# Expert weights with their first row taken off, the bias as a row of the contraction

## The chip, the core and the metric

The kernel runs on one core of a Trainium2 chip. The metric is device microseconds of one execution. The engines are named as in the profile: PE is TensorE (PEld its weight loads), DVE is VectorE, ACT is ScalarE, POOL is GpSimd, SP is SyncE, which here only issues transfers. A transfer runs on up to 16 DMA engines of the core.

## What is computed

The input is x of 16 batches of 512 tokens of 128 words. One block of a network is applied: attention between two layer norms, and then a mixture of experts between two layer norms. The second half is what is touched:

```
xf     = layernorm(x)                                   # 8192 tokens, 128 words, no scale or shift
scores = softmax(xf @ gate_w + gate_b)                  # 16 experts
top_vals, top_idx = top_k(scores, 2)
h = einsum('td,edh->teh', xf, w1) + b1                  # w1: 16 x 128 x 176
g = einsum('td,edh->teh', xf, w3) + b3
a = silu(h) * g
y = einsum('teh,ehd,te->td', a, w2, cw) + cw @ b2       # only the two chosen experts count
z = silu(xf @ sw1 + sb1) * (xf @ sw3 + sb3) @ sw2 + sb2 # shared experts
x = x + layernorm(y + z)
```

## The kernel before

The kernel is written as one program per engine with semaphores between them. Attention and everything per token up to the routing run in a software pipeline over the 16 batches: `body(i)` walks a hand-written list of steps (`ORDER`, with `START` ahead of it and `DRAIN` behind it), and a step belongs to batch i plus an offset. Each engine issues its own part of the steps in that order, and an instruction that waits holds up what is queued behind it on its engine.

While routing a batch, the normalised token goes to a row of `zr` (132 words: 128 of the token, its number, its expert and two weights). POOL writes such rows with an indirect transfer (L851, 8 per batch) to the DRAM table `sorted_scratch`, sorted by expert. After the last batch DVE works out from the counts which block of 128 rows belongs to which expert; SP fills the ends of the regions (L709, 16 transfers), waits for all the scatters, and loads the first blocks (`block_in`, L727).

The expert stage then runs over 144 blocks of 128 rows, 4 to a group and 4 groups to a round. PE does per block n: `x_across` (transpose of block n+1, L1607), the up projection of block n (L1640 and L1642), `a_across` (two transposes of block n-2, L1614) and `down` of block n-3 (L1623, L1624). Up is one accumulation over two products into one PSUM tile of 352 columns, w1's and w3's side by side. The first product (L1640) adds the bias: column n of `blk_own`, a 0/1 table of 48 x 144 that says which expert owns which block, picks from `bias_rows`, which holds the two biases of the 16 experts as three bf16 parts. The second (L1642) is the token times `w13_sb` of the block's expert. ACT copies the transposes out and does the tanh, DVE does the gate (L1349, L1354) and the weighted output (L1324), and POOL scatters each block to `token_scratch` (L907). A last stage reads that back per batch, adds and normalises.

What stands around the edited parts:

- At the start SP loads b1 and b3 (L601, L602). DVE makes the three parts in `splits` (L1152 to L1158) and SP places them in `bias_rows` with three transfers (L658), which in SP's order stand ahead of the first store of the rotated q and k (`parts_scratch`, L697). SP's shuffles (L629, L633) read that store back.
- SP loads w1 and w3 at `i == B - 1` (L668, L669) into space of `qk4` that the even batches have left. In SP's order behind them come the store of x1 of batch 14 (L681), the store of a batch's shared part (L643), the load of x of the last batch for its residual (`xr`, L648), x1 of the last batch (L681), and the routing's tail.
- ACT's copy of a projection to `z` (step W, L1001) waits until x1 of the batch before is stored (`x1_out`). The residual (POOL, L889) waits for `xr_in`.
- DVE's `tails_and_blocks` (L1171 to L1183) makes the tables of blocks from two products of PE with the triangular matrices `upto` and `prior` (L1449).
- Ahead of the expert stage PE waits for `w13_in`, `w2_in` and `p_owned`, issues 6 products whose result is not used (`kept_busy`, L1408) and goes into the first block.

Of the kernel before, what the change touches and what calls it, by code (L numbers as in the profile page):

```python
# [6 lines left out]
F32 = mybir.dt.float32  # L7
BF16 = mybir.dt.bfloat16
# [6 lines left out]
P = 128  # L15
# [8 lines left out]
ROW = P + 4  # L24
# [152 lines left out]
def program(nc, x, Wq, bq, Wk, bk, Wv, bv, Wp, bp, gate_w, gate_b, w1, b1, w3, b3, w2, b2,  # L177
# [17 lines left out]
    with ctx:  # L195
# [218 lines left out]
        w13_sb = view(qk4, F32, [E, 2 * INTER])  # L414
        w2_sb = view(front, F32, [E, 2, P])[0:HALF + 1]
# [14 lines left out]
        upto = sb("upto", [E, NPART, E], BF16)  # L430
        prior = sb("prior", [E, NPART, E], BF16)
        onesb = sb("onesb", [P, P], BF16)
        bias_rows = sb("bias_rows", [P, 2 * INTER], BF16)
        blk_own = sb("blk_own", [P, NBLK], BF16)
        sb1_half = sb("sb1_half", [P, NCH])
        sb1_col = sb("sb1_col", [P, NCH])
        bias_f = view(prob[0], F32, [2 * INTER])[0:E]
        bias_rest = view(prob[1], F32, [2 * INTER])[0:E]
        bias_parts = view(prob[2], BF16, [NPART, 2 * INTER])[0:E]
# [20 lines left out]
        last_blk = sb("last_blk", [NPART * E, 2])  # L460
        past = sb("past", [NPART * E, NBLK], BF16)
# [34 lines left out]
        bias_step = sem("bias_step")  # L496
        bias_split = sem("bias_split")
        sb13_halved = sem("sb13_halved")
        bias_in = sem("bias_in")
# [28 lines left out]
        p_owned = sem("p_owned")  # L528
# [3 lines left out]
        bias_kept = sem("bias_kept")  # L532
        w13_in = sem("w13_in")
        w2_in = sem("w2_in")
# [39 lines left out]
        N_IDENT = 11  # L574
# [16 lines left out]
        def _(sp):  # L591
# [9 lines left out]
            sp.dma_start(bias_f[:, 0:INTER], b1).then_inc(bias_in, 16)  # L601
            sp.dma_start(bias_f[:, INTER:], b3).then_inc(bias_in, 16)  # L602
# [34 lines left out]
            def body(i):  # L637
# [98 lines left out]
            sp.wait_ge(heads_copied, B * NG)  # L736
# [26 lines left out]
        def _(pool):  # L763
            for m, s in ((ident, 0.0), (identb, 0.0), (maskneg, 0.0), (before, 1.0), (upto, 1.0), (prior, 1.0), (onesb, 1.0)):
# [3 lines left out]
            pool.wait_ge(ident0, 9)  # L768
            nc.gpsimd.iota(blank[:], pattern=[[TOPK * P, 2 * SPARE + ROW]], base=(TS - TOPK * P) * P, channel_multiplier=TOPK,
# [19 lines left out]
            for matrix, compare in ((upto, ALU.is_ge), (prior, ALU.is_gt)):  # L789
                nc.gpsimd.affine_select(out=matrix[:], in_=matrix[:], compare_op=compare, fill=0.0, base=0,  # L790
                                        pattern=[[0, NPART], [1, E]], channel_multiplier=-1).then_inc(ident_ready, 1)
# [15 lines left out]
            def body(i):  # L807
                for step in steps_at(i, B):
# [17 lines left out]
                    elif step.what == "rnormal":  # L826
# [3 lines left out]
                        nc.gpsimd.iota(zr[e][:, :, P:P + 1].rearrange("p t c -> p (t c)"), pattern=[[TOPK, NT]],  # L830
# [12 lines left out]
                    elif step.what == "d":  # L843
                        e = b % 2
                        if n == 0:
                            pool.wait_ge(places_ready, b + 1)
# [84 lines left out]
        def _(act):  # L931
# [4 lines left out]
            def body(i):  # L936
                if i == 0:
                    act.wait_ge(bias_kept, 16 * NPART)
# [123 lines left out]
        def _(dve):  # L1062
            nc.vector.memset(chosen[0][:, NK, :], 0.0).then_inc(carry_cleared, 1)
            for n in range(2):
                nc.vector.memset(e_aT[n][P // 2:3 * P // 4, :, :], 1.0).then_inc(ones_filled, 1)
# [6 lines left out]
            for rows in (bias_rows, blk_own, bp_rows):  # L1072
# [45 lines left out]
            def choose(b):  # L1118
# [20 lines left out]
                nc.vector.tensor_copy(zr[e][:, :, P + 1:P + 2], topi[:, :, 0:1])  # L1139
                nc.vector.tensor_copy(zr[e][:, :, P + 2:P + 3], top[:, :, 0:1])  # L1140
                nc.vector.tensor_tensor(zr[e][:, :, P + 3:P + 4], top[:, :, 1:2], top[:, :, 0:1], ALU.subtract).then_inc(row_ready, 1)
# [6 lines left out]
            def splits():  # L1148

                dve.wait_ge(bias_in, 16 * 2)  # L1150
                bs = Steps(bias_step, 3)
                bs.did(nc.vector.tensor_copy(bias_parts[:, 0, :], bias_f))  # L1152
                dve.wait_ge(bias_step, 1)
                bs.did(nc.vector.tensor_tensor(bias_rest, bias_f, bias_parts[:, 0, :], ALU.subtract))
                dve.wait_ge(bias_step, 2)
                bs.did(nc.vector.tensor_copy(bias_parts[:, 1, :], bias_rest))
                dve.wait_ge(bias_step, 3)
                nc.vector.tensor_tensor(bias_parts[:, 2, :], bias_rest, bias_parts[:, 1, :], ALU.subtract).then_inc(bias_split, 1)  # L1158
# [9 lines left out]
            def tails_and_blocks():  # L1168
# [10 lines left out]
                pstep(nc.vector.tensor_copy(last_blk[:], heads_ps[0:NPART * E, 2 * P:2 * P + 2]))  # L1179
# [520 lines left out]
```

## Time and profile before

| | us |
|---|---|
| median of three runs | 1178.4 (1176.73 to 1178.47) |
| the profiled execution | 1179.95 |
| its span in the trace | 1178.2 |
| of it: start-up, up to the first scores on PE (L1527) | 0 to 47.6 |
| attention and routing, pipelined | 47.6 to about 845 |
| routing of the last batch and the tables | about 845 to 889.6 |
| expert stage, first transpose to last product on PE | 889.6 to 1111.0 |
| sum, last layer norm and output | 1111.0 to 1178.2 |

The profile gives for each engine busy time by line and by stretch, the granted clock of PE, the busy share of the 16 DMA engines and the bytes they moved. Overlapping packets of one engine can bring the share of a stretch a little over 1. The chain of waits is followed back from the last instruction: at each step to what released it. What counts for a change is not an engine's share of the whole span, but which wait ends last at the place concerned.

### The profile page before, as it was taken

What the parts mean: (1) busy time and instruction counts of PE and PEld (TensorE: products, weight loads), DVE (VectorE), ACT (ScalarE), POOL (GpSimd) and SP (SyncE); (2) the same over time, 40 slices, a digit from 0 to 9 for tenths busy, and PEclk for the clock granted to TensorE, in tenths of its full rate; (3) what the DMA queues carried; (4) which work ended last, traced back from release to release, by engine and by line L of the source; (5) the groups of instructions that cost most, each with busy time, mean ns of one, the idle gap of its engine ahead of it and who ended that gap; (6) DMA issues with size and microseconds to landing.
All of it is one profiled execution on the core that took longest, in us unless ns stands there. A gap on an engine that the chain in (4) does not pass through costs nothing.

```text
span 1178.2 us, 26814 instructions
## 1 busy us (share of the span) xinstructions
PE 1056.0 (90%) x8471; PEld 686.3 (58%) x8471; DVE 848.5 (72%) x2290; ACT 739.4 (63%) x1617; POOL 840.3 (71%) x979
## 2 busy tenths in 40 slices
PE   4589999999999999999999999999968999999700
PEld 2346555666656656566565665655436888888500
DVE  4587888778787787878878787775334666666486
ACT  1137778677686777767777677777624555555344
POOL 5455768878888788878888776666763666666577
PEclk8579999999999999999999999999989999999955
DMA  3341431333313243132432314233223445444375
GB/s 94 118 153 46 134 89 59 116 97 114 108 61 112 77 136 109 59 114 68 134 109 69 106 59 135 84 71 106 70 88 89 127 126 159 123 126 126 106 230 179
DMA packets 104856, 126.15 MB, mean 107 GB/s; under 512 B 17613, under 2 KB 85518, under 8 KB 100110
## 3 DMA queue, kind: packets, MB, share of 16 engines
q1 hardware_dynamic: 95624, 106.24, 30.6%
q0 software_dynamic: 8704, 18.11, 4.4%
q8 instruction: 71, 1.16, 0.4%
q14 instruction: 67, 0.55, 0.1%
q10 hardware_dynamic: 390, 0.10, 0.1%
HBM read 78.06 MB, written 45.42 MB: 105 GB/s over the span
## 4 chain that ended last, share of the span: by engine, by line
PE 84%; DVE 8%; issue 2%; POOL 2%; DMA 2%; ACT 1%; SPq 1%; POOLq 0%; DVEq 0%; ACTq 0%
PE heads_ps L1499 14%; PE score L1489 13%; PE wide L1527 12%; PE wide L1642 7%; PE wide L1465 6%; PE wide L1529 5%; PE score L1477 3%; PE wide L1623 3%; PE wide L1624 3%; PE score L1614 3%; PE misc L1507 2%; PE wide L1560 2%; PE wide L1640 2%; PE wide L1567 1%; DVE mx L1296 1%
## 5 line engine op out<-in xcount | busy, mean ns | idle before, releaser
L953 ACT ACTIVATE values<-score 128x512 f32<-128x512 f32 (+1 forms) x704 | 371.4, 558 | 122.2 <-PE score L1489 112.0
L1296 DVE TENSOR_REDUCE mx<-wide 128x2 f32<-128x1024 f32 (+3 forms) x384 | 393.0, 1042 | 72.7 <-PE wide L1529 68.3
L1527 PE MATMUL wide<-qk 72*128 72x512 bf16 (+3 forms) x1024 | 246.4, 305 | 7.8 <-DVE mx L1296 4.5
L862 POOL TENSOR_SCALAR_AFFINE_SELECT values<-values 128x512 f32<-128x512 f32 x256 | 173.8, 688 | 108.6 <-ACT values L953 107.3
L1489 PE MATMUL score<-qk 75*128 75x512 bf16 (+3 forms) x1024 | 229.4, 300 | 1.6 <-ACT values L953 0.9
L907 POOL DMA_INDIRECT token_scratch<-spread,e_id x144 | 137.8, 957 | 93.5 <-issue 74.9
L1529 PE MATMUL wide<-maskneg,identb 128*128 128x128 bf16 x1024 | 198.3, 222 | 0.0
L1499 PE MATMUL heads_ps<-values 128*32 128x512 f32 (+3 forms) x2048 | 175.3, 443 | 0.0
L851 POOL DMA_INDIRECT sorted_scratch<-zr,places x128 | 127.3, 995 | 34.1 <-issue 26.2
L1527 PEld LDWEIGHTS wide<-qk 72*128 72x128 bf16 x1024 | 101.0, 99 | 79.2 <-issue 17.3
L1489 PEld LDWEIGHTS score<-qk 75*128 75x128 bf16 x1024 | 87.2, 98 | 97.6 <-ACT values L953 46.7
L1529 PEld LDWEIGHTS wide<-maskneg,identb 128*128 128x128 bf16 x1024 | 101.6, 99 | 28.7 <-issue 8.9
L1642 PE MATMUL wide<-qk,xnT 128*128 x288 | 109.6, 462 | 0.0
L1349 DVE SCALAR_TENSOR_TENSOR s_h<-s_th,wide 128x176 f32<-128x176 f32 x144 | 48.6, 338 | 70.3 <-ACT s_th L1046 70.2
L1465 PE MATMUL wide<-hT,sw_sb 128*128 128x512 f32 (+1 forms) x192 | 94.1, 614 | 1.5 <-DVE s_h L1232 1.5
L1046 ACT ACTIVATE s_th<-wide 128x176 f32<-128x176 f32 x144 | 45.7, 318 | 68.2 <-PE wide L1642 68.2
L1499 PEld LDWEIGHTS heads_ps<-values 128*32 128x32 f32 x2048 | 48.8, 109 | 60.3 <-issue 41.3
L872 POOL TENSOR_TENSOR front<-front,sin_sb 128x256 f32<-128x256 f32 x64 | 48.1, 756 | 20.2 <-DVE front L1273 20.2
L1614 PEld LDWEIGHTS score<-ident,s_th 128*88 128x88 f32 x288 | 35.1, 122 | 39.8 <-issue 24.6
L1623 PE MATMUL wide<-front,e_aT 88*128 x288 | 55.9, 275 | 0.0
L1624 PE MATMUL wide<-front,e_aT 89*128 x288 | 55.7, 274 | 0.0
L1035 ACT ACTIVATE e_aT<-score 88x256 f32<-88x256 f32 x144 | 54.8, 381 | 0.8 <-PE score L1614 0.8
(195 smaller groups left out, 1961.7 us busy)
## 6 DMA issues: line engine op xcount, KB each, us to landing
qk<-parts_scratch SPq DMA_DIRECT2D x192, 192.0 KB
parts_scratch<-spread SPq DMA_DIRECT2D x16, 768.0 KB
qk<-sorted_scratch SPq DMA_DIRECT2D x144, 66.0 KB
front<-token_scratch SPq DMA_DIRECT2D x16, 512.0 KB, 3.8
xt<-attn_x SPq DMA_DIRECT2D x16, 256.0 KB, 8.3
xr<-attn_x SPq DMA_DIRECT2D x16, 256.0 KB, 8.8
x_scratch<-z SPq DMA_DIRECT2D x16, 256.0 KB, 6.5
shared_scratch<-s_out SPq DMA_DIRECT2D x16, 256.0 KB, 8.4
```

Source lines behind the costliest of these rows:

```text
L851: nc.gpsimd.indirect_dma_start(out=sorted_d[:, :], out_offset=bass.IndirectOffsetOnAxis(ap=places[e][:, n:n + 1], axis=0), in_=zr[e][:, n ...
L862: nc.gpsimd.affine_select(out=prob[n][:, :, 0:P], in_=prob[n][:, :, 0:P], compare_op=ALU.is_ge, fill=0.0, base=0, pattern=[[0, HG], [1, P] ...
L907: nc.gpsimd.indirect_dma_start(out=token_d[:, :], out_offset=bass.IndirectOffsetOnAxis(ap=e_id[j][:, k:k + 1], axis=0), in_=e_y[j][:, k, : ...
L953: nc.scalar.activation(free_ap(prob[kb][:, hs_[0], :], [[1, N * len(hs_)]]), score[SCORE_RING.buffer(b, step)][:, 0:N * len(hs_)], ACT.Exp ...
L1296: nc.vector.tensor_reduce(mx[:, h0:h0 + len(hs_), j:j + 1], src, axis=AX.X, op=ALU.max).then_inc(p1_max, 1)
L1465: nc.tensor.matmul(unit[0:m, part, :], w[:, at:at + m], hT[:], start=True, stop=True).then_inc(done, 1)
L1489: last = nc.tensor.matmul(score[SCORE_RING.buffer(b, step)][:, k * N:(k + 1) * N], k4[e][0:SROWS, h, kb * P:(kb + 1) * P], q4[e][0:SROWS, ...
L1499: last = nc.tensor.matmul(heads_ps[32 * h4:32 * h4 + 32, n * P:T], vext[e][:, n, g * HG + h4, :], prob[n][:, h4, :], start=(n == 0), stop= ...
L1527: nc.tensor.matmul(o, q4[e][0:ROWS, h, j * P:(j + 1) * P], k4[e][0:ROWS, h, 0:L], start=True, stop=False)
L1529: last = nc.tensor.matmul(o[:, j * P:L], identb[:], maskneg[:], start=False, stop=True)
L1623: nc.tensor.matmul(o, e_aT[k % 2][0:HALF, 0, :], w2_sb[0:HALF, expert, 0, :], start=True, stop=False)
L1642: nc.tensor.matmul(o, e_xT[k % 2][:], w13_sb[:, of[BG + k], :], start=False, stop=True).then_inc(e_up, 1)
```

## The change

The normalised token sums to zero over its 128 words. So each expert's up projection is the same when the first row of its weights is taken off every row: the first row then is zero, and its place in the contraction is free. The change uses it for the bias.

- The row of a token gets a constant 1 behind its 128 words: `ROW` is 133 words, `zr`'s word 128 is set to 1 once at the start (DVE), the number, the expert and the weights move up by one. A block is transposed from word 1 to word 128, that is words 1 to 127 and the 1.
- `w13_sb` holds in partitions 0 to 126 rows 1 to 127 of w1 and w3, in partition 127 b1 and b3: four transfers at `i == B - 1` in place of two.
- At `i == B`, once attention is through, two more transfers load `w13_first`: the first row of every expert's w1 and w3, the same in all of partitions 0 to 126, by a source step of 0. It lies in `values`, the space of attention's probabilities and of `vext`.
- Ahead of the expert stage one DVE instruction subtracts it from `w13_sb` (127 x 5632 words). PE and SP's later rounds wait for it (`w13_centred`).
- The bias product, `bias_rows`, `blk_own`, `prior`, the three-part split, its two loads and three placing transfers, and two clears are gone.

```diff
-ROW = P + 4
+ROW = P + 5
...
+        w13_first = view(values, F32, [E, 2 * INTER])
...
-            sp.dma_start(bias_f[:, 0:INTER], b1).then_inc(bias_in, 16)
-            sp.dma_start(bias_f[:, INTER:], b3).then_inc(bias_in, 16)
...
-                if i == -3:
-                    sp.wait_ge(bias_split, 1)
-                    sp.wait_ge(rows_cleared, 3)
-                    for r in range(NPART):
-                        sp.dma_start(bias_rows[r * E:(r + 1) * E, :], bias_parts[:, r, :]).then_inc(bias_kept, 16)
...
                 if i == B - 1:
                     sp.wait_ge(p2_scores, (B - 1) * P2_N * NG)
-                    sp.dma_start(w13_sb[:, :, 0:INTER], w1.rearrange("e d h -> d e h")).then_inc(w13_in, 16)
-                    sp.dma_start(w13_sb[:, :, INTER:], w3.rearrange("e d h -> d e h")).then_inc(w13_in, 16)
+                    for n, (w, v) in enumerate(((w1, b1), (w3, b3))):
+                        at = slice(n * INTER, (n + 1) * INTER)
+                        sp.dma_start(w13_sb[0:P - 1, :, at], w[:, 1:, :].rearrange("e d h -> d e h")).then_inc(w13_in, 16)
+                        sp.dma_start(w13_sb[P - 1:P, :, at], v.rearrange("(o e) h -> o e h", o=1)).then_inc(w13_in, 16)
+                if i == B:
+                    sp.wait_ge(heads_copied, B * NG)
+                    for n, w in enumerate((w1, w3)):
+                        sp.dma_start(w13_first[0:P - 1, :, n * INTER:(n + 1) * INTER],
+                                     bass.AP(w.tensor, w.offset, [[0, P - 1], [P * INTER, E], [1, INTER]])).then_inc(w13_first_in, 16)
...
-            sp.wait_ge(heads_copied, B * NG)
+            sp.wait_ge(w13_centred, 1)
             for r in range(1, ROUNDS):
...
+                nc.vector.memset(zr[n][:, :, P:P + 1], 1.0).then_inc(ones_set, 1)
...
-                bs.did(nc.vector.tensor_copy(bias_parts[:, 0, :], bias_f))
...
-                nc.vector.scalar_tensor_tensor(out=blk_own[0:NPART * E, :], in0=iota_blk[0:NPART * E, :], scalar=last_blk[:, 1:2], in1=past[:],
-                                               op0=ALU.is_ge, op1=ALU.subtract).then_inc(p_owned, 1)
...
             dve.wait_ge(p_done, 4)
+            dve.wait_ge(w13_in, 64)
+            dve.wait_ge(w13_first_in, 32)
+            nc.vector.tensor_tensor(w13_sb[0:P - 1, :, :], w13_sb[0:P - 1, :, :], w13_first[0:P - 1, :, :],
+                                    ALU.subtract).then_inc(w13_centred, 1)
...
-            pe.wait_ge(w13_in, 32)
+            pe.wait_ge(w13_centred, 1)
             pe.wait_ge(w2_in, 48)
...
-                nc.tensor.transpose((heads_ps, misc)[k % 2][:, 0:P], e_x[j][:, k, 0:P], ident[:]).then_inc(e_transposed, 1)
+                nc.tensor.transpose((heads_ps, misc)[k % 2][:, 0:P], e_x[j][:, k, 1:P + 1], ident[:]).then_inc(e_transposed, 1)
...
-                    o = wide[k % 2][:, 0, 0:2 * INTER]
-                    nc.tensor.matmul(o, free_ap(blk_own[:, n:n + 1], [[0, P]]), bias_rows[:], start=True, stop=False)
                     pe.wait_ge(e_xT_ready, n + 1)
-                    nc.tensor.matmul(o, e_xT[k % 2][:], w13_sb[:, of[BG + k], :], start=False, stop=True).then_inc(e_up, 1)
+                    nc.tensor.matmul(wide[k % 2][:, 0, 0:2 * INTER], e_xT[k % 2][:], w13_sb[:, of[BG + k], :], start=True, stop=True).then_inc(e_up, 1)
```

The order in which the instructions stand shows three places. The first is one block of the expert stage on PE; before:

```order
L1614 MATMUL score<-ident,s_th 88x128 x2
L1623 ISA
L1623 MATMUL wide<-front,e_aT 128x128
L1624 ISA
L1624 MATMUL wide<-front,e_aT 128x128
L1607 MATMUL heads_ps<-ident,qk 128x128
L1640 MATMUL wide<-bias_rows,blk_own 128x352
L1642 ISA
L1642 MATMUL wide<-qk,xnT 128x352
```

And after the change, with the line numbers of the changed kernel:

```order
L1596 MATMUL score<-ident,s_th 88x128 x2
L1605 ISA
L1605 MATMUL wide<-front,e_aT 128x128
L1606 ISA
L1606 MATMUL wide<-front,e_aT 128x128
L1589 MATMUL heads_ps<-ident,qk 128x128
L1622 ISA
L1622 MATMUL wide<-qk,xnT 128x352
```

The product with `blk_own` is out, and the product with the weights follows the transpose of the next block.

The second is SP from the load of w1 on (`qk<-ffn_w` is w1 or w3 into `w13_sb`, `qk<-ffn_b` the biases, `values<-ffn_w` the first rows, `x_scratch<-z` the store of x1); the first number of a shape is the count of partitions. Before:

```order
L619 DMA qk<-mparts 1x32x128 x3
L668 DMA qk<-ffn_w 128x16x176
L669 DMA qk<-ffn_w 128x16x176
L681 DMA x_scratch<-z 128x512
L643 DMA shared_scratch<-s_out 128x512
L648 DMA xr<-attn_x 128x4x128
L681 DMA x_scratch<-z 128x512
L643 DMA shared_scratch<-s_out 128x512
L705 TENSOR_LOAD tail_row
```

After:

```order
L610 DMA qk<-mparts 1x32x128 x3
L656 DMA qk<-ffn_w 127x16x176
L657 DMA qk<-ffn_b 1x16x176
L656 DMA qk<-ffn_w 127x16x176
L657 DMA qk<-ffn_b 1x16x176
L674 DMA x_scratch<-z 128x512
L634 DMA shared_scratch<-s_out 128x512
L639 DMA xr<-attn_x 128x4x128
L661 DMA values<-ffn_w 127x16x176 x2
L674 DMA x_scratch<-z 128x512
L634 DMA shared_scratch<-s_out 128x512
L698 TENSOR_LOAD tail_row
```

The loads have 127 partitions where they had 128, and two more such loads stand between the load of `xr` and the last store of x1.

The third is DVE between the shared part of the last batch (`s_h`, `s_aT`) and the first block (`e_k`); before:

```order
L1241 TENSOR_TENSOR s_aT<-s_h,s_g 128x512
L1232 SCALAR_TENSOR_TENSOR s_h<-s_th,wide 96x512
L1241 TENSOR_TENSOR s_aT<-s_h,s_g 96x512
L1333 TENSOR_TENSOR e_k<-qk,xnT 128x4
L1349 SCALAR_TENSOR_TENSOR s_h<-s_th,wide 128x176
```

After:

```order
L1222 TENSOR_TENSOR s_aT<-s_h,s_g 128x512
L1213 SCALAR_TENSOR_TENSOR s_h<-s_th,wide 96x512
L1222 TENSOR_TENSOR s_aT<-s_h,s_g 96x512
L1301 TENSOR_TENSOR qk<-qk,values 127x5632
L1318 TENSOR_TENSOR e_k<-qk,xnT 128x4
L1334 SCALAR_TENSOR_TENSOR s_h<-s_th,wide 128x176
```

The subtraction stands behind the last gate of the shared part and ahead of everything that DVE does for the blocks.

## Rows read from the trace of the kernel before

**Rows 1.** The page: its head, and the chain of waits by engine.

```profile
span 1178.2 us, 26814 instructions
...
PE 84%; DVE 8%; issue 2%; POOL 2%; DMA 2%; ACT 1%; SPq 1%; POOLq 0%; DVEq 0%; ACTq 0%
```

**Rows 2.** Busy time by stretch: start:end, length, engines (count), PEclk, DMA share, GB/s.

```profile
850.00:870.00 20.00, 13.74 (x58) 8.03 (x56) 6.77 (x35) 5.61 (x11) 14.73 (x17) 0.83 0.14 49
870.00:890.00 20.00, 11.46 (x56) 5.82 (x55) 8.36 (x29) 5.18 (x10) 8.59 (x9) 0.91 0.37 105
...
950.00:1000.00 50.00, 50.00 (x332) 40.27 (x331) 33.10 (x132) 28.96 (x99) 31.54 (x34) 1.00 0.45 139
```

**Rows 3.** Timeline of PE in one block: start us, us, engine, line, operation.

```profile
1000.90 0.27 PE L1607 MATMUL heads_ps<-ident,qk 128*128 128x128 f32 x1
1001.01 0.31 PE L1640 MATMUL wide<-bias_rows,blk_own 128*128 128x352 bf16 x1
1001.16 0.75 PE L1642 MATMUL wide<-qk,xnT 128*128 x2
...
1002.53 0.31 PE L1640 MATMUL wide<-bias_rows,blk_own 128*128 128x352 bf16 x1
```

**Rows 4.** The line L1640: duration in ns least/median/most, first and last start.

```profile
L1640 PE MATMUL wide<-bias_rows,blk_own x144: 310/310/501, 890.4 to 1107.1; 128*128 128x352 bf16 x144
```

**Rows 5.** Timeline of POOL at the end of the expert stage.

```profile
1112.63 0.96 POOL L907 DMA_INDIRECT token_scratch<-spread,e_id  x1 [0.30 <-issue]
```

**Rows 6.** Chain of waits ahead of the expert stage: start us, us, what.

```profile
882.61 2.27 DMA sorted_scratch<-zr,places
...
885.53 0.37 SPq L727
...
889.60 0.33 PE heads_ps L1607
```

**Rows 7.** Chain of waits in the start-up.

```profile
30.86 0.64 SPq L658
...
32.88 3.91 DMA parts_scratch<-spread
...
40.45 7.04 DMA qk<-parts_scratch
```

**Rows 8.** Timeline of POOL in the start-up.

```profile
29.31 2.54 POOL L892 TENSOR_TENSOR spread<-spread 128x512 bf16<-128x512 f32 x2 [1.06 <-ACT spread L1021]
```

**Rows 9.** Timeline of SP's queue from the load of w1 on.

```profile
816.96 0.59 SPq L668 DMA_DIRECT2D qk<-ffn_w  x1
...
822.02 2.01 SPq L681 DMA_DIRECT2D x_scratch<-z  x1
...
843.50 0.38 SPq L648 DMA_DIRECT2D xr<-attn_x  x1
```

**Rows 10.** Stretches with transfers of 128 partitions (820 to 827) and of 24.

```profile
820.00:827.00 7.00, 6.70 (x40) 2.28 (x39) 1.80 (x10) 4.87 (x11) 5.46 (x9) 0.76 1.14 351
41.00:47.00 6.00, 1.09 (x4) 0.71 (x4) 0.00 (x0) 0.60 (x1) 5.65 (x7) 0.50 0.51 164
```

**Rows 11.** The page: queues of SP and of ACT (packets, MB, share); ACT's transfers.

```profile
q1 hardware_dynamic: 95624, 106.24, 30.6%
q10 hardware_dynamic: 390, 0.10, 0.1%
```

**Rows 12.** Timeline of ACT: the projection of the last batch.

```profile
848.61 0.60 ACT L1001 ACTIVATE z<-wide 128x512 f32<-128x512 f32 x1 [1.45 <-PE wide L1580]
```

**Rows 13.** Timelines of DVE (first) and POOL (two) before the expert stage.

```profile
880.78 0.69 DVE L1241 TENSOR_TENSOR s_aT<-s_h,s_g 96x512 f32<-96x512 f32 x1 [0.44 <-ACT s_g L987]
...
879.80 0.95 POOL L851 DMA_INDIRECT sorted_scratch<-zr,places  x1 [0.30 <-issue]
881.06 1.24 POOL L851 DMA_INDIRECT sorted_scratch<-zr,places  x1 [0.31 <-issue]
```

**Rows 14.** The line L1280 (DVE, two operands in SBUF), duration in ns least/median/most.

```profile
L1280 DVE TENSOR_TENSOR front<-front,cos_sb x16: 1210/1211/1644, 17.2 to 669.7; 128x1024 f32<-128x1024 f32 x16
```

More of the change, by code:

```diff
@@ L459, in program @@
         spare_b = sb("spare_b", [E, P], BF16)
-        last_blk = sb("last_blk", [NPART * E, 2])
-        past = sb("past", [NPART * E, NBLK], BF16)
+        last_blk = sb("last_blk", [E, 1])
+        past = sb("past", [E, NBLK], BF16)
         blk_f = view(xnT[0], F32, [NBLK])
@@ L527, in program @@
         p_experts = sem("p_experts")
-        p_owned = sem("p_owned")
         ones_filled = sem("ones_filled")
@@ L531, in program @@
         p_done = sem("p_done")
-        bias_kept = sem("bias_kept")
         w13_in = sem("w13_in")
+        w13_first_in = sem("w13_first_in")
+        w13_centred = sem("w13_centred")
+        ones_set = sem("ones_set")
         w2_in = sem("w2_in")
@@ L573, in program @@
         N_FW = 16 * (7 + 2 * NCH)
-        N_IDENT = 11
+        N_IDENT = 10
         GROUPS = NBLK // BG
@@ L763, in _ @@
         def _(pool):
-            for m, s in ((ident, 0.0), (identb, 0.0), (maskneg, 0.0), (before, 1.0), (upto, 1.0), (prior, 1.0), (onesb, 1.0)):
+            for m, s in ((ident, 0.0), (identb, 0.0), (maskneg, 0.0), (before, 1.0), (upto, 1.0), (onesb, 1.0)):
                 nc.gpsimd.memset(m[:], s).then_inc(ident0, 1)
@@ L788, in _ @@
                                     pattern=[[1, P]], channel_multiplier=-1).then_inc(ident_ready, 1)
-            for matrix, compare in ((upto, ALU.is_ge), (prior, ALU.is_gt)):
-                nc.gpsimd.affine_select(out=matrix[:], in_=matrix[:], compare_op=compare, fill=0.0, base=0,
-                                        pattern=[[0, NPART], [1, E]], channel_multiplier=-1).then_inc(ident_ready, 1)
+            nc.gpsimd.affine_select(out=upto[:], in_=upto[:], compare_op=ALU.is_ge, fill=0.0, base=0,
+                                    pattern=[[1, E]], channel_multiplier=-1).then_inc(ident_ready, 1)
             def inverse_deviation(out_, var, added, before, done, sums=vareps):
@@ L845, in body @@
                         if n == 0:
+                            if b == 0:
+                                pool.wait_ge(ones_set, 2)
                             pool.wait_ge(places_ready, b + 1)
@@ L1064, in _ @@
             for n in range(2):
+                nc.vector.memset(zr[n][:, :, P:P + 1], 1.0).then_inc(ones_set, 1)
+            for n in range(2):
                 nc.vector.memset(e_aT[n][P // 2:3 * P // 4, :, :], 1.0).then_inc(ones_filled, 1)
@@ L1071, in _ @@
                 nc.vector.memset(vext[n][:, :, :, HS:HS + 1], 1.0).then_inc(filled, 1)
-            for rows in (bias_rows, blk_own, bp_rows):
+            for rows in (bp_rows,):
                 nc.vector.memset(rows[:], 0.0).then_inc(rows_cleared, 1)
@@ L1447, in body @@
                         pe.wait_ge(p_done, 1)
-                        for o, w in ((heads_ps[0:NPART * E, 2 * P:2 * P + 1], upto), (heads_ps[0:NPART * E, 2 * P + 1:2 * P + 2], prior)):
-                            last = nc.tensor.matmul(o, w[:].rearrange("s r e -> s (r e)"), nblk_b[:], start=True, stop=True)
-                        last.then_inc(p_ends, 1)
+                        nc.tensor.matmul(heads_ps[0:E, 2 * P:2 * P + 1], upto[:], nblk_b[:], start=True, stop=True).then_inc(p_ends, 1)
                     elif step.what == "rows":
@@ L1455, in body @@
                         for o, w in ((score[0], onesb[0:E, :]), (score[1], spare_b[:])):
-                            last = nc.tensor.matmul(o[:, 0:NBLK], w, past[0:E, :], start=True, stop=True)
+                            last = nc.tensor.matmul(o[:, 0:NBLK], w, past[:], start=True, stop=True)
                         last.then_inc(p_experts, 1)
```

44 lines of the change are left out of this document (11 added, 33 removed).

## The prediction

> **What bounds the kernel now.** I read the chain of waits first, then the stretches, then the expert stage instruction by instruction. PE holds 84% of the chain [rows 1], and in the middle of the expert stage it is busy all the time while DVE, ACT and POOL have idle time [rows 2]. So instructions taken out of PE's row there are worth their full spacing. Ahead of that stage PE is not the bound: there the chain goes from POOL's last scatter to SP's first block load and on to the first transpose [rows 6], and in the start-up from SP's transfers through the store and the shuffles of q and k [rows 7]. So I cost the change in three places: the 144 blocks, the start-up, and the stretch from the load of w1 to the first block, 817 to 889.6 us.
>
> **The bias product, a gain.** In a block the bias product starts at 1001.01 and the next product at 1001.16, so it takes 0.15 us of PE's 1.52 us (from 1001.01 to 1002.53) [rows 3]. It stands 144 times on the path [rows 4]: 144 x 0.15 = **21.6 us**. Next late is POOL, which back to back needs 0.96 + 0.30 = 1.26 us for a block's scatter [rows 5], under the new 1.37. DVE's 33.1 us and ACT's 29.0 us in the 33 blocks of 50 us [rows 2] are 1.00 and 0.88 us a block. The full 0.15 us is kept.
>
> **The start-up, a small gain.** SP's three placing transfers start at 30.86 and the store of q and k follows at 32.88 [rows 7]. What else that store waits for, POOL's third part, is done at 29.31 + 2.54 = 31.85 [rows 8]. Without the three transfers the store leaves at about 31.95, so 0.9 us is saved (0.5 if DVE's next small operations fall into POOL's, 1.0 at most). The shuffles and PE's first scores follow this store, so it carries through.
>
> **Edits at nothing.** The table of owners and the second triangular product go from DVE and PE at 873 to 875 us, beside POOL's scatters, which end last there [rows 6]. Two clears of `zr` take the place of two others. A row of 133 words moves 0.8% more bytes; PE waits for no block after the first. No row shows a transpose that begins one word off. I take 0 for it; if it took twice its 0.11 us [rows 3], that would be 16 us lost.
>
> **The subtraction.** DVE takes 0.69 us for 512 words with two operands in SBUF [rows 13] and 1.21 us for 1024 [rows 14], so 0.52 us for each further 512: 0.69 + 10 x 0.52 = 5.9 us for 5632 words. It can begin when the last gate ends, at 881.5 [rows 13], if its four loads are there, and would end at 887.4, with the first transpose at 889.60 [rows 6]. So it is hidden, but only under that condition.
>
> **The loads, and here the change loses.** w1 and w3 were two transfers of 128 partitions x 16 pieces of 704 B. Now they are two of 127 partitions, and the first rows are two more of 127. The question is on how many DMA engines a transfer of 127 rows runs. The trace has three sorts of rows for that. While only the shuffles of 24 partitions run, the 16 engines are busy to 0.51, and to 1.14 in the loads of 128 [rows 10]. One shuffle takes 7.04 us to land and the next is issued 0.7 us later [rows 7], so several were in flight in that stretch, and they stood in line on the same half of the engines. ACT's queue has 390 packets [rows 11]. Its only transfers are two of 3 partitions x 64 pieces: 384 packets of data, and 6 more, 3 for each. If each engine closes its share with one packet, these ran on 3 engines. Counted like that, SP's queue, with 16 closing packets for 128 rows, 11 for the 88 of w2, 8 for the shuffles (whose DRAM side has 8 rows) and so on, comes to 95,624, which is its row to the packet [rows 11]. So the number of engines is the largest up to 16 that divides the rows evenly on both sides. 127 is prime: **one engine**.
>
> The Trainium skill says this outright (DMA: Bandwidth & Descriptors, section "Why a DMA increments its semaphore by 16 and not by 1"): the count is the largest up to 16 that divides both slowest dimensions, each engine used posts one increment, and "127 partitions or a `[1, 1]` scalar → 1". The queue counts of this trace agree with it; no transfer of 127 rows is in it.
>
> What one engine needs: 4 x 127 x 16 = 8128 pieces. With 16 engines saturated they moved 351 GB/s [rows 10], 21.9 for each, so 704 B in 32.1 ns; the eight of the shuffles did 164 / 8 = 20.5 GB/s each, no faster for being fewer. 8128 x 32.1 ns = **261 us**. Bounds: a piece's own time without overlap is 1.14 times as long, 36.6 ns (297 us); as much the other way is 27.6 ns (224 us).
>
> They begin at 816.96 [rows 9]. About 2 us go to start and landing (the last scatter's was 2.27 [rows 6]), and some 10 us to the engine's sixteenth of everything else: 20 x 0.14 + 20 x 0.37 = 10 us of engine time from 850 to 890 [rows 2]; I keep 5 to 15. So the last piece lands at 817 + 2 + 261 + 10 = 1090 us. What waits for it:
> - In the same engine's line, behind w1 and w3, are its shares of the x1 store and of `xr`, issued at 822.02 and 843.50 before [rows 9]. ACT's copy to `z` of the last batch, 848.61 [rows 12], waits for that store. Half of 261 us from 817 is about 950, so the routing of the last batch comes about 100 us later, near 990. That is still before 1090, so it adds nothing to the end.
> - Behind the first rows stand SP's last x1 store, the tail fills and the first blocks. From the last scatter's landing (884.9) to the first transpose (889.60) it is 4.7 us [rows 6], and the tails have to land first: the first transpose comes some 10 us after the last piece. The subtraction (5.9 us) and PE's fillers (under 2 us) end a little earlier.
>
> First transpose at about 1100 in place of 889.60: **+210 us**. Bounds: 817 + 2 + 224 + 5 + 8 = 1056 (+166) and 817 + 2 + 297 + 15 + 12 = 1143 (+253).
>
> **The sum.** 210 - 21.6 - 0.9 = **+188 us**, between 144 and 231. It is made on the profiled execution (1179.95, its span 1178.2 and 1.75 around it); the same difference on the median gives 1178.4 + 188 = **1366 us**, between 1322 and 1409.
>
> **Rivals.**
> 1. Faster: the 127 rows are spread over all the engines. For it: before, both loads landed in some 11 us, and nothing of 127 rows is in the trace. Against it: the packet counts. Then the first rows, issued behind `xr` at about 844, land by 860, and the subtraction runs at 881.5 to 887.4. It would meet POOL's last scatter, 882.61 [rows 6]. The only scatter that began inside a DVE operation with both operands in SBUF, at 881.06 inside 880.78 to 881.47, took 1.24 us where its neighbour took 0.95 [rows 13]. Held to 887.4 the last scatter ends 4.8 us later, and SP's block loads with it: 4.8 - 21.6 - 0.9 = -17.7, **1160.7 us**; not held, 1156. The Trainium skill (SBUF — State Buffer, "Who interferes with whom") has the rule that such a DVE instruction contends with a GpSimd instruction that reads SBUF. The 1.24 us row agrees with it.
> 2. Only w1 and w3 run on one engine, and the first rows, whose DRAM side repeats one row, on all. Then half the pieces, 130 us: `z` waits until about 817 + 2 + 130 + 6 = 955 in place of 848.6, +106 for all behind it, and with the 4.8: 106 + 4.8 - 22.5 = +88, **1267 us**. Against it: the source has 127 steps, of size 0 but counted.
> 3. Four transfers on four different engines. Then w1 lands after 65 us and the first rows at about 844 + 2 + 65 + 10 = 921, the first transpose at about 931, +41 - 22.5 = +19, **1197 us**. Against it: the shuffles kept to half the engines with several in flight [rows 7, 10].
>
> **How the numbers follow.** Forecast 0.82, rival 1 0.10, rival 2 0.04, rival 3 0.03, and 0.01 that gains and losses meet. A measurement of this kernel tells about 0.2%, 2.4 us, from no change. Slower: 0.82 + 0.04 + 0.03 = 0.89; faster 0.10; same 0.01. The range takes the forecast's bounds, 1320 to 1410, which leaves out the rivals, 0.18.
>
> **What would show it.** Right: in the stretch from 820 to 1080 the DMA share is about 0.07, one engine of 16, and the bytes some 22 GB/s; ACT's last `z` waits until about 950 for a transfer, DVE's subtraction for one until about 1090; the blocks stand 1.37 us apart. A share over 1 from 817 to 828 as before, and a first transpose near 890 or 895, would be rival 1. A DVE instruction of 5.9 us with a stretched scatter beside it would show the port. Blocks still 1.52 us apart would show that PE's bias product filled a wait, and blocks over 1.4 that the transpose or POOL costs more. What makes the forecast wrong by most is one engine's rate when it runs alone, of which there is no row.

## The result, and the profile after

The changed kernel takes **1364.8 us** (median, 1362.8 to 1367.1) beside 1177.2 us for the kernel before on the same chip: ratio 1.159, 95% interval 1.1577 to 1.1603. The profiled execution has a span of 1362.9 us where before it was 1178.2, 184.7 us more. Head of the page and chain of waits by engine, against [rows 1]:

```profile
span 1362.9 us, 26657 instructions
...
PE 69%; SPq 21%; DVE 5%; DMA 2%; issue 1%; POOL 1%; ACT 0%; POOLq 0%; DVEq 0%
```

SP's queue had 1% of the chain and has 21% now. The timeline of SP from the load of w1 on (start, duration in us), against [rows 9], shows where:

```profile
815.22 0.44 SPq L656 DMA_DIRECT2D qk<-ffn_w  x1
815.71 63.17 SPq L657 DMA_DIRECT2D qk<-ffn_b  x1
878.92 0.44 SPq L656 DMA_DIRECT2D qk<-ffn_w  x1
879.40 63.96 SPq L657 DMA_DIRECT2D qk<-ffn_b  x1
943.48 0.52 SPq L674 DMA_DIRECT2D x_scratch<-z  x1
...
945.01 67.96 SPq L661 DMA_DIRECT2D values<-ffn_w  x2
1013.08 64.36 SPq L674 DMA_DIRECT2D x_scratch<-z  x1
...
1079.66 8.10 SPq L702 DMA_DIRECT2D sorted_scratch<-blank  x16
1091.52 9.49 SPq L720 DMA_DIRECT2D qk<-sorted_scratch  x16
```

Each of the four transfers of 127 rows (L656 twice, L661 twice) is issued in half a microsecond, and the transfer behind it then stands at its issue for 63 to 67 us, whatever it is: one row of a bias, the second transfer of first rows (67.49 us of the line with x2), or a store of 128 partitions. The four holds are 259 us together, of which 127 stand ahead of the x1 store at 943.48. Two stretches, against [rows 10] (the last three columns are PE's granted clock, the DMA share and GB/s):

```profile
850.00:900.00 50.00, 0.00 (x0) 0.00 (x0) 0.00 (x0) 0.00 (x0) 0.00 (x0) 0.54 0.07 22
1000.00:1050.00 50.00, 0.00 (x0) 0.00 (x0) 0.00 (x0) 0.00 (x0) 0.00 (x0) 0.50 0.07 22
```

PE, DVE, ACT and POOL are idle, 0.07 of 16 DMA engines is one engine, and it moves 22 GB/s. The packets of SP's queue say the same: counted as for [rows 11], with one closing packet for each engine of a transfer, 4 x 2033 and 2 x 32 come with the new loads if each of the four runs on one engine, 4288 go, and the page has these 3908 more than before, 99,532. ACT's last copy to `z` [rows 12] and the subtraction wait for these transfers, ACT first, then DVE:

```profile
948.61 0.60 ACT L993 ACTIVATE z<-wide 128x512 f32<-128x512 f32 x1 [103.22 <-DMA x_scratch<-z]
```

```profile
1081.71 6.02 DVE L1301 TENSOR_TENSOR qk<-qk,values 127x5632 f32<-127x5632 f32 x1 [101.53 <-DMA values<-ffn_w]
```

The chain of waits into the expert stage, against [rows 6], runs through SP and not through the subtraction, which is over at 1087.73:

```profile
1013.08 64.36 SPq L674
...
1087.42 3.42 DMA sorted_scratch<-blank
...
1093.51 2.00 DMA qk<-sorted_scratch
1095.55 0.47 PE heads_ps L1589
```

In the middle of the stage the blocks stand 1.37 us apart, where [rows 3] had 1.52 (PE's timeline):

```profile
1200.75 0.76 PE L1622 MATMUL wide<-qk,xnT 128*128 x2
...
1202.12 0.76 PE L1622 MATMUL wide<-qk,xnT 128*128 x2
```

So the 184.7 us are: first product 205.8 us later (890.71 to 1096.48), from the first product to POOL's last store of tokens 20.4 us shorter (223.2 to 202.7), and the rest 0.6 us shorter.

### The profile page after: what moved, and what is told of

Same layout as the page of the kernel before. It is cut to its first block, busy times and chain, and to the rows that moved or that the text cites. A ratio compares the mean times of both kernels' runs of the same rounds, so it can differ in the third digit from the quotient of the medians.

```text
span 1362.9 us, 26657 instructions
## 1 busy us (share of the span) xinstructions
PE 1038.4 (76%) x8326; PEld 668.7 (49%) x8326; DVE 851.9 (63%) x2286; ACT 739.1 (54%) x1617; POOL 839.4 (62%) x977
## 4 chain that ended last, share of the span: by engine, by line
PE 69%; SPq 21%; DVE 5%; DMA 2%; issue 1%; POOL 1%; ACT 0%; POOLq 0%; DVEq 0%
PE heads_ps L1482 11%; PE wide L1510 11%; PE score L1472 10%; SPq L657 9%; PE wide L1622 6%; PE wide L1448 5%; SPq L661 5%; SPq L674 5%; PE wide L1512 4%; PE score L1460 3%; PE wide L1605 2%; PE wide L1606 2%; PE score L1596 2%; PE misc L1490 2%; PE wide L1543 2%; DVE mx L1277 1%
## 5 line engine op out<-in xcount | busy, mean ns | idle before, releaser
L1448 PEld LDWEIGHTS wide<-hT,sw_sb 128*128 128x128 f32 (+1 forms) x192 | 33.1, 187 | 131.0 <-ACT z L993 101.6
L1393 PE MATMUL heads_ps<-onesb 128*128 128x512 bf16 x31 | 10.4, 495 | 110.5 <-DVE qk L1301 103.3
L984 ACT ACTIVATE s_out<-score 128x512 f32<-128x512 f32 x16 | 9.6, 598 | 137.3 <-DMA shared_scratch<-s_out 103.7
L1086 DVE BATCH_NORM_STATS2 st<-z 128x6 f32<-128x128 f32 x64 | 14.0, 281 | 111.9 <-ACT z L993 111.9
L788 POOL TENSOR_SCALAR vareps<-mv 128x4 f32<-128x4 f32 x32 | 7.7, 241 | 111.6 <-DVE mv L1090 111.1
```

What stands on the lines that cost most here:

```text
L1448: nc.tensor.matmul(unit[0:m, part, :], w[:, at:at + m], hT[:], start=True, stop=True).then_inc(done, 1)
```

## The experiments

Three theories of the loss were to be told apart: one engine for 127 rows; something in the source of the first rows or in the number of pieces; and something else of the change, such as the freed row or the subtraction.

**All four transfers cut into 112 and 15 rows.**

```
-  sp.dma_start(w13_sb[0:P - 1, :, at], w[:, 1:, :]...)
+  for lo, hi in ((0, 112), (112, P - 1)):
+      sp.dma_start(w13_sb[lo:hi, :, at], w[:, lo + 1:hi + 1, :]...)
   (the same cut for w13_first)
```

> The changed kernel, with each of the four transfers of 127 rows cut into one of 112 rows and one of 15. Nothing else differs. Theory (a transfer runs on as many engines as the largest number up to 16 that divides its rows, so 127 rows run on one, 112 on sixteen, 15 on fifteen): the loss goes altogether. DMA share over 1 for some 4 to 6 us behind 815, the first rows landed by about 862, DVE's subtraction of 5.9 us at about 881.5. Then either POOL's last scatter is held by the subtraction (its ports in SBUF), which gives 1160, or it is not, 1155: both are before's 1178.4 less 21.6 for the bias product and 1.5 for the start-up, the first with 4.8 us added. Rival (the loss comes from the size-0 step of the source of the first rows, or from the number of pieces, not from the number of engines): the time stays at 1300 to 1365.

1165.6 us, ratio 0.9875 (0.9839 to 0.9911): the whole loss is gone, with the same bytes in the same pieces of 704 B. In the stretch of w1 and w3 the share is over 1:

```profile
816.00:824.00 8.00, 7.22 (x47) 2.28 (x44) 1.85 (x11) 5.49 (x12) 6.18 (x9) 0.72 1.06 219
```

It is 5.6 us over the expected 1160, which has 4.8 us for a held scatter in it. POOL's timeline shows that hold:

```profile
880.46 0.96 POOL L847 DMA_INDIRECT sorted_scratch<-zr,places  x1 [0.30 <-issue]
881.73 6.80 POOL L847 DMA_INDIRECT sorted_scratch<-zr,places  x1 [0.31 <-issue]
888.84 0.96 POOL L847 DMA_INDIRECT sorted_scratch<-zr,places  x1 [0.30 <-issue]
```

DVE's subtraction ran from 881.68 to 887.69. The scatter that began 0.05 us behind it ended 0.84 us after it, so it was held for all of the subtraction, 5.84 us, and it was the last but one, not the last. From its start to the first product it is 14.94 us for 9.65 before, 0.5 us more than expected. The rest lies elsewhere in the profile: the scatter starts 0.7 us later than before where the start-up's gain should have brought it 1.5 us forward, and from the first product to POOL's last store of tokens it takes 203.3 us where 201.6 was expected. Why the scatter comes so late is open.

**Each pair alone.** In one run only the first rows are cut, in the next only w1 and w3.

> The changed kernel, with only the two transfers of the first rows cut into 112 and 15 rows; w1 and w3 still come in 127 rows each. Theory (each transfer of 127 rows holds SP for 63 us, and what stands behind it in SP's program with it): SP is held from 815 to 944, ACT's copy to z for the last batch waits until about 948.6 as in the changed kernel, so everything behind it is 100 us late; the first rows are then there by 960 and the first transpose comes at about 990. Sum: 1178.4 + 100 - 23.1 = 1255, or 1260 if a scatter is held by the subtraction. Rival (only the number of pieces on the one engine counts, the z store not): half of the pieces, first transpose about 130 us before the 1095.6 of the changed kernel, 1235. Rival (the size-0 step of the first rows is the cause): 1156 to 1160.

> The changed kernel, with only w1 and w3 cut into 112 and 15 rows; the first rows still come in two transfers of 127. Theory (SP is held 2 x 64 to 66 us by them): they are issued at about 844, SP comes free at about 976 and only then issues the last store of x1, the tail fills and the first blocks, which took 18 us in the changed kernel: first transpose at about 994, 104 us late, 1178.4 + 104 - 23.1 = 1260. The routing of the last batch is not late (z copied near 848). The losses of the two pairs, 100 and 104, would then add up to the changed kernel's 206. Rival (the two pairs are late for one common reason, such as the 127 partitions on the SBUF side): both halves give nothing, or each gives the whole loss back.

Measured: 1265.2 us, ratio 1.0725 (1.0692 to 1.0757), with w1 and w3 left in 127 rows, and 1258.7 us, ratio 1.0683 (1.0647 to 1.0719), with the first rows left. The first is 5 us over the expected 1260, as the first experiment was over its own, and its last scatter is held too (6.67 us). Over the first experiment the two are 99.6 and 93.1 us, together 192.7, where the changed kernel is 199.2 over it. So the pairs nearly add up; 6.5 us are left. The held scatter doesn't explain them, since neither the second of the two nor the changed kernel has one. Between these two kernels the first rows' issue moves from 840.44 to 945.01, 104.6 us, 5 more than w1 and w3 cost alone; the two holds behind it are 2.4 us longer. `z` is copied at 950.13 in the one and at 844.60 in the other. In the other SP's timeline has the first rows and the store behind them:

```profile
840.44 65.59 SPq L662 DMA_DIRECT2D values<-ffn_w  x2
906.14 64.36 SPq L675 DMA_DIRECT2D x_scratch<-z  x1
```

The size-0 step of the source makes no difference: its 127 steps count as the 127 rows of w1 do.

**The kernel before, with nothing but 127 rows.**

```
-  sp.dma_start(w13_sb[:, :, 0:INTER], w1.rearrange("e d h -> d e h"))
+  for lo, hi in ((0, P - 1), (P - 1, P)):
+      sp.dma_start(w13_sb[lo:hi, :, at], w[:, lo:hi, :].rearrange("e d h -> d e h"))
   (w3 likewise)
```

> The kernel before, in which w1 and w3 each come as a transfer of 127 rows and one of the last row, in place of one of 128. Nothing else of the change is in it. Theory (one engine, 63 to 65 us for each transfer, in which SP is held at the transfer that follows): w1 issued at about 817, SP free at about 946, z of the last batch copied at about 950 in place of 848.6, everything behind it 101 us later: 1178.4 + 101 = 1279. Rival (the loss needs something else of the change, such as the freed row or the subtraction's wait): 1178.

1280.1 us, ratio 1.0861 (1.0815 to 1.0908), SP held for 127.92 us over the four transfers. So the loss that w1 and w3 bring needs nothing else of the change. One row fewer in two loads costs 102 us.

**125 rows and 2.**

> The changed kernel, with each of the four transfers cut into 125 and 2 rows. Theory (number of engines = the largest up to 16 that divides the rows): 125 rows run on 5 engines, 400 pieces of 704 B on each at 31 to 32 ns, 12.6 us for a transfer: SP is held about 25 us for w1 and w3 (815 to 841) and as long for the first rows (844 to 870), the DMA share in the first of these stretches is 5/16 = 0.31 with little else beside it, and all four are there before DVE is free at 881.5, so the time is that of the first experiment, 1163 to 1168. Rival (only multiples of 16 rows are spread, everything else runs on one engine): as the changed kernel, 1360. Rival (all rows are spread but 127 is a special case): a share over 1 for 4 to 6 us.

1162.0 us, ratio 0.985 (0.9819 to 0.9881). The stretch of w3 and SP's hold in the chain of waits:

```profile
828.00:839.00 11.00, 11.00 (x94) 7.14 (x94) 4.44 (x26) 8.23 (x17) 8.03 (x11) 1.00 0.39 119
```

```profile
827.10 12.58 SPq L657
```

12.58 us for 400 pieces is 31.5 ns for a piece, and 63.17 us for 2032 pieces 31.1 ns: with 125 rows five engines work, each at the rate of the one. The 119 GB/s are five times the 22 of the one engine and some 10 beside them, which is what these 11 us move in the kernel before. That only multiples of 16 are spread is out, and so is a special place of 127. The packets of SP's queue, with one closing packet for each engine, agree: the pages have 120 more than in the changed kernel for the four transfers in 112 and 15 rows, 4 x (16 + 15 - 1), and 24 more with 125 and 2 rows, 4 x (5 + 2 - 1). The rule of the Trainium skill that the prediction leaned on (DMA: Bandwidth & Descriptors, "Why a DMA increments its semaphore by 16 and not by 1") gives 16, 15, 5 and 1 engines for 112, 15, 125 and 127 rows; the runs agree with it.

**Who holds the x1 store: the engine's line, or SP?** The prediction put it down to the one engine, behind whose pieces the store's sixteenth would stand. This run is the one with only the first rows cut, and in it ACT issues the three transfers that SP held behind w1 and w3.

```
+  if b == B - 1:                                   # ACT, ahead of its last copy to z
+      act.wait_ge(x1_ready, B - 1)
+      act.dma_start(x1[B - 2], flat(z[:])).then_inc(x1_out, 16)
+      act.dma_start(xr[:], x_v[B - 1]).then_inc(xr_in, 16)
   (the store of s_out of batch B - 3 likewise, behind ACT's copy; all three are taken from SP)
```

> The run in which only w1 and w3 come in 127 rows, and in it the three transfers of the last batches that SP held behind them (the store of x1, the load of xr, the store of s_out) are issued by ACT on its own queue, ahead of its copies. Theory A (SP is held, the one engine's line is not what counts: a transfer of another queue passes): ACT's last copy to z comes at 853 to 858 in place of 950, the routing is done near 890, and the end waits for SP alone, free at about 945: first rows issued at once, subtraction at about 962, tail fills and blocks behind SP's stores, first transpose about 973 to 976, some 22 us before that run's 996.6: 1240 to 1246. Theory B (my prediction's: the store's sixteenth on the busy engine stands in the line behind all pieces of w1 and w3, whichever queue it comes from): z stays near 945 to 950 and the time at 1262 to 1267.

1247.5 us, ratio 1.0585 (1.0538 to 1.0632), 17.7 us less than with SP as issuer. ACT's timeline:

```profile
847.25 0.33 ACTq L997 DMA_DIRECT2D x_scratch<-z  x1
...
852.88 0.60 ACT L1001 ACTIVATE z<-wide 128x512 f32<-128x512 f32 x1 [7.08 <-DMA x_scratch<-z]
```

SP stood at an issue from 817.62 to 884.58 in this time, with w1 under way on its one engine, and the store from ACT's queue landed 5.6 us after its issue. So it is SP that is held; the engine doesn't keep another queue's packets waiting. The end gained less than 22 us because SP came free at 950.0, not 945, and its tail fills took 5.06 us to land.

**The bias product by itself.** The kernel before without its 144 bias products; the bias of the experts is left out of its result.

> The kernel before, without its bias product (144 instructions of PE) and nothing else: the bias of the experts is left out of the result. Theory: a block takes 1.37 us in place of 1.52, 144 x 0.15 = 21.6 us less: 1157. If the product filled a wait of PE in some blocks, or if a block's first product now takes the weight load that the bias product had hidden, less: the changed kernel's blocks stage was 20.6 us shorter, so 1158 is as likely; over 1165 would say that the gain of the changed kernel's stage came from elsewhere (the transposes or the rows).

1157.4 us, ratio 0.981 (0.9784 to 0.9836), 22.7 us less than the kernel before beside it (interval 19.4 to 25.5), against 21.6 worked out. In the chain of waits the blocks are 1.37 us apart:

```profile
1000.59 0.59 PE wide L1641 x2
...
1001.96 0.59 PE wide L1641 x2
```

Over some 100 blocks in the middle of the stage it is 1.517 us a block before, 1.371 in the changed kernel and here: 144 x 0.146 = 21.0 us. From the first product to POOL's last store of tokens it took 201.7 us, 21.5 less than before, the changed kernel 20.4 less. The difference between the two lies in the first blocks, which differ in PE's granted clock: 0.50 (the lower of its two levels, 1.2 GHz) and 0.59 in the first 4 us of the changed kernel, which begins after 4.7 us without work, 0.50 and 0.65 in those of the kernel before, after 2.9 us without work, and 1.00 in this run, where PE's fillers end at 889.59 and the first transpose starts at 889.63.

**The subtraction behind the scatters.** The four loads cut as in the first experiment, DVE waiting for the landing of the last scatters, PE for the subtraction only behind the first transpose.

```
+  dve.wait_ge(d_out[(B - 1) % 2], B // 2 * 16 * NK)
```

> The first experiment (112 and 15 rows for all four), and DVE's subtraction waits for the landing of the last batch's scatters, and PE waits for the subtraction behind the first transpose, not ahead of it. Theory (the subtraction holds POOL's scatter by 4.8 us when it runs beside it): the scatter at 882.6 takes 0.95 us again, the subtraction runs from about 885 to 891, beside SP's block loads, and the first product comes at about 891 as before, so 1155 to 1156, and 4 to 5 us faster than the first experiment. Rival (no hold): the same as the first experiment or up to 1 us slower, 1155 to 1157.

1161.8 us, ratio 0.985 (0.9819 to 0.988): 3.8 us under the first experiment on the medians; the hold is gone (the last scatter takes 0.96 us again). But it is 6 us over the expected 1155 to 1156. One us of them is PE's wait for the subtraction, which ends at 892.34. The chain of waits has 3 more, the last scatter landing 5.30 us after its start where [rows 6] had 2.27:

```profile
880.89 5.30 DMA sorted_scratch<-zr,places
886.18 0.03 issue
```

While the scatters and the tail fills run, the DMA engines are busy to 0.99 and move 156 GB/s:

```profile
875.00:882.00 7.00, 5.36 (x23) 2.73 (x23) 2.97 (x5) 1.91 (x3) 5.32 (x6) 0.79 0.99 156
```

In the kernel before, the same 7 us (the same tail fills and scatters, begun 1.7 us later, rows of 528 B in place of 532) have:

```profile
875.00:882.00 7.00, 4.02 (x7) 1.38 (x8) 4.60 (x9) 1.91 (x3) 5.48 (x6) 0.76 0.66 193
```

**Rows of 132 words, then a signal of POOL, then rows of 136 words.** The first scatters `zr` from word 1 on, since no block reads word 0.

```
-  in_=zr[e][:, n // TOPK, :]
+  in_=zr[e][:, n // TOPK, 1:]                      # ROW = P + 4 in DRAM and in e_x
```

> The late subtraction again, with rows of 132 words (528 B) in DRAM and in the blocks, as in the kernel before: the rows of zr keep 133 words, but word 0, which no block reads, is not scattered. The transposes then begin at word 0 of a block again. In the run of the late subtraction the last scatter landed 5.3 us after its start (2.27 before) and the 16 tail fills 4.1 us after issue (2.3 before), at a DMA share of 1.24. Theory (rows of 532 B are written more slowly than rows of 528 B where scatters and tail fills come together): the landings are back at about 2.3 us, the subtraction starts at about 883.3 and ends at 889.4, the first product comes about 3 us sooner: 1158.5 to 1159. Rival (the landing was late because the tail fills met the scatters at another moment, or for the subtraction's changed place): as the late subtraction, 1161.5 to 1162. If the transpose one word off cost anything, the blocks come closer than 1.37 us.

> As the run with rows of 132 words, but DVE's subtraction waits for a one-word write of POOL that stands behind the last scatter, not for the landing of the scatters. Theory: the subtraction starts some 0.2 us after POOL's last scatter ends (about 882), runs beside the landing and SP's block loads, holds nobody, and ends at about 888, ahead of the first product. If the landings are short again: 1156.5 to 1157.5, about 1.5 us faster than the run with rows of 132 words. If they stay long, the first transpose is at 890 and this gives 1159 to 1160. Rival (the subtraction slows what it runs beside, the block loads into SBUF or POOL's write): no faster than the run with rows of 132 words.

> The run in which POOL signals the subtraction, with rows of 136 words (544 B) in place of 132 (528 B); the three words more are ones. Theory (a row of 532 B is slow to write beside other writes because its rows don't start on multiples of 16 B): 544 B are as quick as 528 B, the last scatter lands 2.3 to 2.6 us after its start, the DMA share from 5 to 10 us ahead of the first block load stays under 0.8, and the time is within 2 us of the run with the signal at 528 B. Rival (every byte over 528 costs, as a longer row): the last scatter lands 4 to 5 us after its start, the share goes over 1, and it is 2 to 3 us slower.

Measured: 1156.6 us, ratio 0.9818 (0.9793 to 0.9843); 1159.0 us, ratio 0.9831 (0.9805 to 0.9856); 1161.2 us, ratio 0.985 (0.9819 to 0.9881). The last scatter lands in 2.30 us in the first:

```profile
878.09 2.30 DMA sorted_scratch<-zr,places
```

and the share is back, with 528 B (the run with the signal) and with 544 B (136 words):

```profile
875.00:882.00 7.00, 3.84 (x10) 1.60 (x9) 4.74 (x9) 1.99 (x4) 5.43 (x6) 0.69 0.63 184
```

```profile
879.00:886.00 7.00, 3.32 (x9) 0.85 (x8) 5.13 (x11) 2.60 (x4) 5.28 (x6) 0.74 0.65 190
```

Counted alike, as the 7 us that begin 2 us behind the first tail fill, the four profiles in which rows of 532 B are scattered beside the tail fills have 0.93 to 0.95 at 165 to 169 GB/s, and the six with 528 or 544 B 0.63 to 0.65 at 185 to 190. In the changed kernel, where the scatters were over by then, the tail fills of 532 B have 0.48 at 137 GB/s. So it is not the longer row that is slow beside other writes but the row of 532 B; 528 and 544 are multiples of 16. Other lengths, and whether the start of a row or the length of a piece does it, were not tried.

The three medians don't stand in the order of the stretch that was changed. From the start of the last scatter to the first product it is 8.10 us before, 12.30 with the late subtraction, 9.21 with rows of 528 B, and 7.98 with the signal, at 528 and at 544 B alike. With the signal the subtraction is hidden in full:

```profile
883.58 0.11 POOL L853 MEMSET last_seen<- 128x1 f32 x1
...
883.82 6.03 DVE L1308 TENSOR_TENSOR qk<-qk,values 127x5632 f32<-127x5632 f32 x1 [2.91 <-POOL last_seen L853]
```

What the profiles show beside it is in part the start-up and PE's clock. In the run with the signal the chain of waits begins with a load of `sin` that takes 9.44 us, and the store of q and k comes at 34.56, where the profile of 528 B without the signal, the fastest execution of its six, has it at 31.52:

```profile
5.64 9.44 DMA sin_sb<-sin
...
34.56 4.19 DMA parts_scratch<-spread
```

From the first product on, the first 4 us have a granted clock of 0.59 with the signal at 528 B and 1.00 in the other two, and the way to POOL's last store of tokens takes 202.6 us in place of 201.6. With 544 B the last scatter begins 3.5 us later than with the signal at 528 B, at nearly the same start-up (34.21); where that comes from is open. All three beat both kernels, by 1.5 to 1.8% against the kernel before. Which of the first two is the faster these runs don't settle: by the stretch it is the one with the signal, by 1.2 us.

## Why the prediction was right, and where a step was off

**The sum.** Predicted +188 (144 to 231), 1366 us; measured +187.5 on the medians, 1364.8. The mechanism that carries the sum, one engine for each transfer of 127 rows, is shown. That the two times meet to about 1 us is luck: the last piece came 8 us sooner than worked out, the tail behind it was 4 us longer than taken, and the two profiled executions are 184.7 us apart, not 187.5.

**One engine for 127 rows**: shown, by the share of 0.07, by the packets of SP's queue and by five runs that changed the number of rows alone. **A piece on it**: by SP's holds 31.1 to 31.7 ns for three of the transfers, 33.2 for the third, which was issued just behind three others, where 32.1 was taken and 27.6 to 36.6 allowed; this was the open figure, since no row of before had one engine alone.

**"In the same engine's line, behind w1 and w3, are its shares of the x1 store and of `xr`"**: this step failed, though its number (about 950, came 948.6) held. What held the store is SP, at the issue of the next transfer; a store from ACT's queue passed in 5.6 us. The two give the same time here because both end with the last piece of w3.

**The first transpose at about 1100**: 1095.55. The last piece was there by 1081.7, 8 us sooner than worked out. But the tail after it was longer than the 10 us taken: 13.8 us from the subtraction's start, or 18.1 from SP's release at 1077.44 over the tail fills, which landed in 3.42 us, and the first blocks.

**Bias product, -21.6**: the mechanism holds, 144 blocks shorter by 0.146 us where 0.15 was read off two rounded starts, 21.0 us; the changed kernel's stage kept 20.4 of it, the rest being PE's clock in its first blocks.

**Start-up, -0.9**: -1.5 in the trace of the changed kernel (store of q and k at 31.36 for 32.88), where POOL's third part ended at 31.33, 0.5 us sooner than the prediction took. Where `sin` landed 5.5 to 8.5 us after its issue, six profiles without the three placing transfers have this store at 31.36 to 31.81 and three with them at 32.80 to 33.30, 1.0 to 1.9 us apart; the other small edits of the start-up, such as the two bias loads, are in this too. The other four without them have 33.42 to 34.56, and there `sin` took 8.9 to 9.6 us. This spread is larger than the gain, so the medians can't show the term.

**The subtraction, 5.9 us**: 6.02. **Edits at nothing**: the transpose one word off costs nothing, 1.37 us a block with it and without it. "A row of 133 words moves 0.8% more bytes" missed what such a row does to the writes, 3 us beside the scatters; in the changed kernel the tail fills came 100 us after the scatters and had a share of 0.48.

**Rival 1** (1160.7 with the scatter held, 1156 not) describes the cut kernel, which took 1165.6. The hold was there, by the mechanism of the single row of 1.24 us [rows 13], but 5.84 us and on the scatter before the last; with 125 and 2 rows it was the last, 6.61 us long, and the time 1162.0. The Trainium skill (SBUF — State Buffer, "Summary: rules for kernel authors") has the side that comes second blocked until the first instruction is over; the scatter that ended 0.84 us behind the subtraction agrees with it. **Rival 2** (1267) describes the run in which only the first rows are cut, which took 1265.2; in the changed kernel their 127 steps of size 0 ran on one engine too. **Rival 3** has the transfers run beside each other, but from 850 to 900, across the step from w1 to w3, it is one engine's share of 0.07.

## What to carry to other kernels

Count the rows of a transfer before you take one off: 128 ran on 16 engines, 127 on one, and the price is not only that transfer but all that its queue's issuer has to issue behind it, 63 to 67 us each time here. Cut such a load into parts that divide well (112 and 15 cost nothing that the runs show). And when an operation comes off a busy engine, look at what its replacement stands beside: a subtraction of two SBUF operands beside POOL's scatters, or a row of 532 B in place of 528 written beside other writes, took back 3 to 6 us of 21.6 until it was moved.

## What was not expected of the hardware

- SP stands at the issue of the next transfer until the engines of the last one have nearly emptied: 63 to 67 us behind 2032 pieces on one engine (free at 1077.44, the last piece landed by 1081.71), 12.6 behind 400 on each of five. A transfer issued by ACT meanwhile lands as usual (5.6 us).
- Rows of 532 B written to DRAM beside other writes: share 0.93 to 0.99 at 156 to 169 GB/s, where rows of 528 and 544 B have 0.63 to 0.66 at 184 to 193 GB/s. The tail fills of 532 B with no scatters beside them have 0.48 at 137 GB/s.
- A load of 16 KB in the start-up (`sin`) lands 5.5 to 9.6 us after its issue from one profile to the next, and where it lands late the store of q and k comes up to 3 us later, more than some of the terms that were predicted.
